# Channel attention's constants made inside a shortened embedding stage

## The diff under test

The embedding's bias comes in as a matmul of its rows with ones. The statistics are read from the sum in PSUM, which is 256 times h, and mean and variance are kept beside it in the same bank. From that one variance ScalarE takes two roots, one for the first norm and one for both norms in a row. VectorE makes the new residual, h plus the first norm, in one pass from PSUM, and ScalarE the second norm in one pass from PSUM. norm_w is multiplied into the qkv weights, and norm_b, through fp32 matmuls with those weights, into the qkv bias; this is done between the tiles, in steps 4 to 14 of the stage. Patches have three buffers and PSUM four; the weights are loaded and split in two parts; the loops are unrolled.

```diff
@@ new function @@
+def attention_constants(nc, ctx, d):
...
+    PARTS = ((slice(0, D), -SCORE * WS), (slice(D, 3 * D), WS))
+    def sync(sp):
+        sp.dma_start(w_raw[:, :, :], d["qkv0_w"]).then_inc(loaded, 16)
+        sp.dma_start(norm_w[:, :], d["norm_wcol"]).then_inc(loaded, 16)
+        sp.dma_start(norm_b[:, :], d["norm_bcol"]).then_inc(loaded, 16)
+        for row in (0, 32):
+            sp.dma_start(bias_raw[row:row + 1, :], d["qkv0_b"]).then_inc(loaded, 16)
+    def scalar(act, j):
+        if j == 4:
+            act.wait_ge(loaded, 80)
+            for n, (part, factor) in enumerate(PARTS):
+                act.activation(norm_ws[:, n, :], norm_w[:, :], ACT.Copy, scale=factor).then_inc(scaled, 1)
+            act.wait_ge(scaled, 2)
+        if 4 <= j < 4 + DC:
+            k = j - 4
+            for n, (part, factor) in enumerate(PARTS):
+                act.activation(c.w_pair[:, HI, k, part], w_raw[:, k, part], ACT.Copy, scale=norm_ws[:, n, k:k + 1]).then_inc(w_hi, 1)
+        if j == 12:
+            act.wait_ge(added, 5)
+            for part, factor in PARTS:
+                act.activation(c.bias_rows[0:1, part], bias[0:1, part], ACT.Copy, scale=factor)
+                act.activation(bias_hi[32:33, part], bias[32:33, part], ACT.Copy, scale=factor).then_inc(rounded, 1)
+    def vector(dve, j):
+        if j == 4:
+            dve.wait_ge(loaded, 80)
+            for k in range(DC):
+                dve.tensor_copy(norm_bs[:, k, :], norm_b[:, k:k + 1].to_broadcast([P, 33])).then_inc(spread, 1)
+            dve.memset(c.bias_rows[:, :], 0.0).then_inc(added, 1)
+        if 6 <= j < 6 + DC:
+            k = j - 6
+            dve.wait_ge(w_hi, 2 * k + 2)
+            for n, (part, factor) in enumerate(PARTS):
+                dve.scalar_tensor_tensor(c.w_pair[:, LO, k, part], w_raw[:, k, part], norm_ws[:, n, k:k + 1], c.w_pair[:, HI, k, part],
+                                         ALU.mult, ALU.subtract)
+        if j == 10:
+            dve.wait_ge(summed, 1)
+            for row in (0, 32):
+                dve.tensor_tensor(bias[row:row + 1, 0:2 * D], c.ps_b[row:row + 1, :], bias_raw[row:row + 1, 0:2 * D], ALU.add).then_inc(added, 1)
+                dve.tensor_tensor(bias[row:row + 1, 2 * D:3 * D], c.ps_v[row:row + 1, 0:D], bias_raw[row:row + 1, 2 * D:3 * D],
+                                  ALU.add).then_inc(added, 1)
+        if j == 14:
+            dve.wait_ge(rounded, 2)
+            for part, factor in PARTS:
+                dve.scalar_tensor_tensor(c.bias_rows[32:33, part], bias[32:33, part], factor, bias_hi[32:33, part], ALU.mult, ALU.subtract)
+    def tensor(pe, j):
+        if j != 8:
+            return
+        pe.wait_ge(spread, DC)
+        for out, part in ((c.ps_b[0:33, :], slice(0, 2 * D)), (c.ps_v[0:33, 0:D], slice(2 * D, 3 * D))):
+            for k in range(DC):
+                mm = pe.matmul(out, norm_bs[:, k, :], w_raw[:, k, part], start=(k == 0), stop=(k == DC - 1))
+        mm.then_inc(summed, 1)
...
@@ embed_and_norm: its new steps (the old ones, go out) @@
-def embed_and_norm(nc, d, keep):
+def embed_and_norm(nc, d, keep, ahead):
...
+        ps_embed = ctx.enter_context(nc.psum_tensor("ps_embed", [P, HELD, 512], F32))
...
+            def load(t):
+                if t >= DEEP:
+                    sp.wait_ge(patches_split, t - DEEP + 1)
+                sp.dma_start(patches[:, t % DEEP, :, :].rearrange("p c t -> p (c t)"),
+                             d["patches"][t]).then_inc(patches_loaded[t % DEEP], 16)
+            sp.dma_start(w_raw[:, 0:HALF, :], d["tok_w"][:, 0:HALF, :]).then_inc(w_loaded[0], 16)
+            load(0)
+            sp.dma_start(w_raw[:, HALF:FC, :], d["tok_w"][:, HALF:FC, :]).then_inc(w_loaded[1], 16)
+            load(1)
+            load(2)
+            ahead.sync(sp)
+            for t in range(3, TILES):
+                load(t)
...
+            def hi(t):
+                act.wait_ge(patches_loaded[t % DEEP], 16 * (t // DEEP + 1))
+                if t >= DEEP:
+                    act.wait_ge(embedded, t - DEEP + 1)
+                act.activation(patches_pair[:, t % DEEP, HI, :, :], patches[:, t % DEEP, :, :], ACT.Copy).then_inc(patches_hi, 1)
+            def root(t):
                 act.wait_ge(h_known, t + 1)
+                for k in range(2):
+                    out = act.activation(std[:, t % 2, k:k + 1], mean_var(t)[:, 1:2], ACT.Sqrt, bias=eps[:, k:k + 1],
+                                         scale=(1.0, 1.0 + EPS)[k])
+                out.then_inc(std_made, 1)
+            def norm(t):
+                if t >= 2:
+                    act.wait_ge(transposed, t - 1)
+                wait_apart(act, residual_made, t + 1, passed)
+                act.activation(n0[:, t % 2, :], held(t), ACT.Identity, bias=shift[:, t % 2, 1:2],
+                               scale=rstd[:, t % 2, 1:2]).then_inc(n0_made, 1)
+            def out_hi(t):
+                act.wait_ge(transposed, t + 1)
+                act.activation(normed_t[:, HI, :, t * P:(t + 1) * P],
+                               ps_t[:, t % 2, 0:D].rearrange("p (c t) -> p c t", c=DC), ACT.Copy).then_inc(t_hi, 1)
+            act.wait_ge(consts_loaded, 32)
+            act.wait_ge(bias_zeroed, 1)
+            act.activation(bias_rows[0:1, :], bias_raw[0:1, :], ACT.Copy, scale=WS)
+            act.activation(bias_hi[32:33, :], bias_raw[32:33, :], ACT.Copy, scale=WS).then_inc(bias_rounded, 1)
+            w_hi_(0)
+            hi(0)
+            w_hi_(1)
+            hi(1)
+            act.wait_ge(ident_made, 5)
+            for j in steps(0, 4):
+                if j + 2 < TILES:
+                    hi(j + 2)
+                if 0 <= j - 1 < TILES:
+                    root(j - 1)
+                if 0 <= j - 2 < TILES:
+                    norm(j - 2)
+                if 0 <= j - 4 < TILES:
+                    out_hi(j - 4)
+                ahead.scalar(act, j)
...
+            for t in range(TILES):
                 pool.wait_ge(patches_hi, t + 1)
+                pool.tensor_tensor(patches_pair[:, t % DEEP, LO, :, :], patches[:, t % DEEP, :, :], patches_pair[:, t % DEEP, HI, :, :],
                                    ALU.subtract).then_inc(patches_split, 1)
...
+            def h_stats(t):
+                dve.wait_ge(embedded, t + 1)
+                dve.bn_stats(stats[:, t % 2, :], held(t)).then_inc(h_summed, 1)
+            def h_mean_var(t):
                 wait_apart(dve, h_summed, t + 1, passed)
+                dve.bn_aggr(mean_var(t), stats[:, t % 2, :]).then_inc(h_known, 1)
+            def invert(t):
+                if t >= 2:
+                    dve.wait_ge(n0_made, t - 1)
                 dve.wait_ge(std_made, t + 1)
+                dve.reciprocal(rstd[:, t % 2, :], std[:, t % 2, :]).then_inc(rstd_made, 1)
+            def shifts(t):
                 dve.wait_ge(rstd_made, t + 1)
+                dve.scalar_tensor_tensor(shift[:, t % 2, :], mean_var(t)[:, 0:1].to_broadcast([P, 2]), -1.0, rstd[:, t % 2, :],
+                                         ALU.mult, ALU.mult).then_inc(shift_made, 1)
+                dve.scalar_tensor_tensor(grow[:, t % 2:t % 2 + 1], unit(t), 1.0, rstd[:, t % 2, 0:1],
+                                         ALU.mult, ALU.add).then_inc(shift_made, 1)
+            def update(t):
+                dve.wait_ge(shift_made, 2 * t + 2)
+                dve.tensor_scalar(residual[:, t, :], held(t), grow[:, t % 2:t % 2 + 1], shift[:, t % 2, 0:1],
+                                  ALU.mult, ALU.add).then_inc(residual_made, 1)
+            def out_lo(t):
                 dve.wait_ge(t_hi, t + 1)
+                dve.tensor_tensor(normed_t[:, LO, :, t * P:(t + 1) * P],
+                                  ps_t[:, t % 2, 0:D].rearrange("p (c t) -> p c t", c=DC),
+                                  normed_t[:, HI, :, t * P:(t + 1) * P], ALU.subtract).then_inc(t_split, 1)
+            dve.memset(bias_rows[:, :], 0.0).then_inc(bias_zeroed, 1)
+            dve.memset(ps_embed[:, :, D + 2:D + 3], 1.0 / WS).then_inc(unit_made, 1)
+            dve.wait_ge(bias_rounded, 1)
+            dve.scalar_tensor_tensor(bias_rows[32:33, :], bias_raw[32:33, :], WS, bias_hi[32:33, :],
+                                     ALU.mult, ALU.subtract).then_inc(bias_made, 1)
+            w_lo(0)
+            w_lo(1)
+            dve.wait_ge(unit_made, 1)
+            for j in steps(1, 5):
+                if 0 <= j - 5 < TILES:
+                    out_lo(j - 5)
+                if 0 <= j - 1 < TILES:
+                    h_stats(j - 1)
+                if 0 <= j - 2 < TILES:
+                    invert(j - 2)
+                if 0 <= j - 1 < TILES:
+                    h_mean_var(j - 1)
+                if 0 <= j - 2 < TILES:
+                    shifts(j - 2)
+                    update(j - 2)
+                ahead.vector(dve, j)
...
+            def embed(t):
+                pe.wait_ge(patches_split, t + 1)
+                if t >= HELD:
```

(157 more changed lines are left out.)

70 lines of the change are left out of this document (7 added, 63 removed).

## The program it belongs to

```python
h = einsum('bnf,df->bnd', patches, W) + b              # 3136 tokens, 768 -> 256
x0 = (h - mean(h)) / sqrt(var(h) + 1e-5)               # _layernorm
n = (x0 - mean(x0)) / sqrt(var(x0) + 1e-5) * norm_w + norm_b
qkv = n @ qkv_w.T + qkv_b                              # 64 images of 49 tokens
w = softmax(einsum('ncq,nck->nqk', q, k * scale), axis=2)
a = einsum('nqk,nck->ncq', w, v)
h = h + a @ proj_w.T + proj_b + x0
# then experts, twelve layers of linear attention and a last block
```

## Baseline

| What the profile shows | us |
|---|---|
| profiled execution, time / span | 2057.41 / 2055.7 |
| first embedding matmul starts | 11.43 |
| last low half of the embedding stage starts | 129.28 |
| qkv weight load issued | 129.97 |
| VectorE busy in 20:40, 60:80, 100:120 | 19.16, 19.74, 19.75 |
| TensorE busy there | 13.56, 14.13, 13.08 |
| granted TensorE clock there, share of full speed | 0.81, 0.84, 0.90 |

### One profiled run, no edit

How to read it: one execution, slowest core, us unless ns; L and a number is a source line. 1 busy time by engine, 2 the same in 40 slices (tenths; PEclk the granted TensorE clock), 3 DMA queues, 4 the chain that set the end, 5 groups by cost and what they waited for, 6 DMA issues and landing times. The chain is left out here.

```text
span 2055.7 us, 70412 instructions
## 1 busy us (share of the span) xinstructions
PE 1746.0 (85%) x29603; PEld 1114.4 (54%) x29604; DVE 1267.6 (62%) x2568; ACT 1083.7 (53%) x1956; POOL 1061.2 (52%) x836
## 2 busy tenths in 40 slices
PE   5659977018999993299999999999999999999967
PEld 4437755017888882055555555555555555555545
DVE  6977769315454645755656656566565656656568
ACT  3336652114444532346666666666666666665444
POOL 4523332540000004567777777777777777777511
PEclk9879998559999996599999999999999999999979
DMA  3253010133222213210000000000000000000001
GB/s 117 85 196 132 2 48 1 63 114 124 82 82 87 87 42 100 67 35 29 3 29 3 29 28 3 28 3 28 3 29 29 3 28 3 28 3 3 3 17 48
DMA packets 40988, 94.61 MB, mean 46 GB/s; under 512 B 5836, under 2 KB 23504, under 8 KB 38674
## 3 DMA queue, kind: packets, MB, share of 16 engines
q1 hardware_dynamic: 35556, 77.45, 10.9%
q0 software_dynamic: 4736, 12.85, 2.0%
q10 hardware_dynamic: 432, 0.39, 0.1%
HBM read 58.76 MB, written 31.92 MB: 44 GB/s over the span
## 5 line engine op out<-in xcount | busy, mean ns | idle before, releaser
L1687 PE MATMUL ps_kv<-layer_w_pair,pair 128*128 128x512 f16 x2304 | 546.1, 380 | 0.0
L1617 DVE SCALAR_TENSOR_TENSOR kv<-ps_kv,kv_b 128x512 f32<-128x512 f32 x384 | 265.4, 691 | 381.2 <-PE ps_kv L1687 366.0
L1514 POOL TENSOR_TENSOR kv_pair<-kv,kv_pair 128x1024 f16<-128x1024 f32 x192 | 410.0, 2136 | 136.1 <-ACT kv_pair L1555 136.0
L1687 PEld LDWEIGHTS ps_kv<-layer_w_pair,pair 128*128 128x128 f16 x2304 | 209.5, 98 | 227.1 <-issue 0.9
L1525 POOL TENSOR_TENSOR outer_pair<-outer,outer_pair 128x1024 f16<-128x1024 f32 x96 | 205.0, 2136 | 129.4 <-ACT outer_pair L1585 129.4
L1555 ACT ACTIVATE kv_pair<-kv 128x1024 f16<-128x1024 f32 x192 | 200.9, 1047 | 128.6 <-DVE kv L1617 128.6
L1585 ACT ACTIVATE outer_pair<-outer 128x1024 f16<-128x1024 f32 x96 | 101.5, 1057 | 230.6 <-DVE outer L1636 230.6
L132 PE MATMUL ps_q_or_x<-pair,layer_w_pair 128*128 128x392 f16 x1152 | 213.5, 334 | 7.2 <-PEq L1212 7.2
L132 PE MATMUL ps_q_or_x<-y_pair,layer_w_pair 128*128 128x392 f16 x1152 | 209.6, 332 | 1.4 <-DVE state L1644 1.2
L1252 POOL MEMSET ident_f<- 128x128 f32 x1 | 0.2, 205 | 344.0 <-POOLq L1025 344.0
L132 PEld LDWEIGHTS ps_q_or_x<-pair,layer_w_pair 128*128 128x128 f16 x1152 | 111.1, 97 | 102.4 <-DVE layer_w_pair L1391 7.6
(11 more groups left out here) (252 smaller groups left out, 2901.3 us busy)
## 6 DMA issues: line engine op xcount, KB each, us to landing
queue<-zeros SPq DMA_DIRECT2D x21, 512.0 KB, 5.8
patches<-in_patches_dram SPq DMA_DIRECT2D x25, 384.0 KB, 3.0
layer_w_raw<-in_qkv_w_dram SPq DMA_DIRECT2D x12, 768.0 KB, 4.2
expert_w_raw<-in_in_w_dram SPq DMA_DIRECT2D x8, 1024.0 KB, 4.8
expert_w_raw<-in_out_w_dram SPq DMA_DIRECT2D x8, 1024.0 KB, 7.4
x_tile<-queue SPq DMA_DIRECT2D x28, 256.0 KB, 2.7
answers<-y_tile SPq DMA_DIRECT2D x27, 256.0 KB, 2.2
answers<-zeros SPq DMA_DIRECT2D x8, 512.0 KB, 5.7
```

Source lines behind the costliest of these rows:

```text
L1514: pool.tensor_tensor(kv_pair[:, parity, j, LO], kv[:, j], kv_pair[:, parity, j, HI], ALU.subtract).then_inc(kv_split, 1)
L1617: dve.scalar_tensor_tensor(kv[:, j, p % BATCH, :], ps_kv[:, p % 2, :], 1.0 / WS, kv_b[:, s, :], ALU.mult, ALU.add).then_inc(kv_copied, 1)
L1687: mm = pe.matmul(ps_kv[:, p % 2, :], x, w_qkv[:, b, m, D:3 * D], start=(n == 0), stop=(n == len(terms) - 1))
```

## Measured

Faster: a run takes 2.3% less time than it did.

The kernel takes 2010.07 us, the median of four runs (2007.63 to 2011.18), against 2057.78 us for the kernel before in the same comparison: a ratio of 0.9767, 95% interval 0.975 to 0.9784, or 47.7 us less. The profiled execution took 2010.04 us, its span is 2008.0 us.

The account below looks back on a forecast made before the run. VectorE was taken to bound the old embedding stage. Start at 8.5 us, 77 us for 25 tiles, 4 for constants and 5 for drain end it near 95 us; attention starts 42 us earlier: 2016 us, range 2004 to 2030.

Parts of the forecast that it names:

- VectorE bounds the old stage: Embedding stage before the change: VectorE works 19.7 to 19.8 of every 20 us, holding attention's first matmul back to 138.9 us.
- The ring of VectorE and ScalarE: New embedding tile: VectorE 2.1 us, ScalarE's norm and eviction 0.76 us, handovers 0.2 us; about 3.1 us, 77 us for 25.
- TensorE at 2.7 us a tile: New embedding tile: 19 matmuls at 0.117 us make 2.2 us, with two transposes at 0.25 us 2.7 us.
- The constants lengthen the stage by 4 us: Embedding stage: making the attention's constants inside the tile steps lengthens it by about 4 us.
- The drain of 5 us: End of the embedding stage: the drain takes about 5 us, and the stage ends near 95 us.
- The attention waits only for GpSimd's fills: Attention's start: only GpSimd's fills, ending some 2 us after the stage, hold it; first matmul near 97 us.
- The other side: Embedding stage: ring pauses keep TensorE at half rate, 5.1 us a tile, kernel about 2066 us; slower was given 0.03.

## Review

### Why the forecast was right, and where its sizes were off

**The main cause.** The time fell because a tile of the embedding stage now takes 2.76 us where it took about 4.6 us, VectorE having been what set both the old time and, with ScalarE, the new one; the attention's first matmul moved from 138.88 to 92.05 us, and with it the end, 47.7 us in all. Forecast were 2016 us, 42 us less, from this cause, and that was right in its mechanism. Steps between kernels that were run show how the 46.8 us are made up, read at that first matmul: keeping VectorE's two norms from standing behind GpSimd, 18.6 us (138.88 to 120.31); dropping the passes for norm_w and norm_b on top, 14.5 us (to 105.85, in one execution); dropping the second set of statistics, moving the norm to ScalarE, the earlier start and the third buffer, the remaining 5.9 us (to 99.96, the changed kernel with the constants made in the attention's stage; this is net of a longer making of them, 15.6 us from the first load in place of 8.9); making the constants between the tiles, 7.9 us (to 92.05). Another order of the steps would share them out otherwise.

**VectorE bounds the old stage.** Right, but not as it was meant. VectorE's 19.2 to 19.8 us busy of every 20 were read as work. They held a wait: the second norm, a pass from SBUF to SBUF, had a median of 1.73 us and took 0.40 us where GpSimd was idle. With the inverse roots read from PSUM, and all passes kept, the norms took 0.47 us beside GpSimd, and the kernel took 2040.77 us against 2062.85 us. TensorE's granted clock rose too in that kernel, but VectorE was still busy 19.2 to 19.7 us of every 20 from 20 to 100 us, and its passes became 18.1 us shorter in all where the attention began 18.6 us earlier, so VectorE's time accounts for the step. The Trainium skill, in "SBUF — State Buffer", section "Who interferes with whom", says that VectorE's fast modes for passes from SBUF to SBUF take the port pair that GpSimd uses and that the later of the two waits for the whole instruction, while a pass with one SBUF operand outside those modes does not meet it; the traces agree, with 1.78 us beside a GpSimd pass of 1.64 us, and 0.47 us in the other form; no run shows the mode or the port itself. The change is free of that wait in its tile passes: the update from PSUM took 543 to 546 ns in all 25 tiles. The forecast never named it, since it priced only the new passes; that cost nothing in the sum, but the reason given for the old time lacked it.

**The ring of VectorE and ScalarE sets the new time of a tile.** Right: with VectorE's low half of the transpose moved behind the statistics, so that VectorE had work while ScalarE's norm and eviction ran, a tile after the constants took 2.29 us and the kernel 2004.15 us. The forecast summed the ring to 3.1 us; that was too long by 0.34 us, 8.5 us over 25 tiles, and it is the main term behind a forecast 6 us too high, partly made up for by the constants and the drain, which were put too short. It added whole lengths, but passes in a row on VectorE overlap: the low half shows 0.42 us and the statistics start 0.34 us after it, the two small passes for the shift and the growth start 0.04 us apart while each shows 0.15 us. In the other direction, update and norm were put at 0.42 and 0.38 us and took 0.54 and 0.56 us. Start to start, the ring is 1.24 us from the low half to the update, 0.65 us to the norm, 0.47 us to the eviction and 0.40 us back: 2.76 us.

**TensorE at 2.7 us a tile.** Too long by 0.4 us: where nothing else held it, embedding and transposes took 2.29 us. The two transposes were put at 0.5 us and take 0.22 us start to start; the 19 matmuls were put at 2.2 us and take 2.07 us.

**The constants lengthen the stage by 4 us.** They cost 5.7 us: with them out, the stage's last low half started at 83.70 us and not 89.37 us. Some of it may again be GpSimd: a split of the qkv weights over 512 columns with both operands in SBUF averaged 1.44 us in the steps, where GpSimd's passes run beside it, and took at most 0.74 us with the constants made in the attention's stage, when GpSimd was done. No run tests this by itself.

**The drain of 5 us,** the time from the last tile's embedding to the end of the stage. Mis-sized too: from the end of the last tile's embedding matmuls, about 79.9 us, to the end of the last low half at 89.8 us it took 9.9 us. TensorE runs tiles ahead, and what it leads by goes round the ring in the drain, where a turn is no shorter for the missing embedding. The 25 tiles with the constants took 71.6 us (8.24 to 79.9) against 81 us in the sum, the drain 5 us more, and so the stage ended at 89.8 us in place of 95.

**The attention waits only for GpSimd's fills.** Right: 2.3 us lie from the end of the embedding stage to the attention's first matmul, and it is released by the last fill. With the constants made there again, by the same passes, it took 15.6 us from the first load, and the kernel 2017.46 us.

**The other side: pauses in the ring would keep TensorE at half its rate, and the kernel at 2066 us.** It did not come: the granted clock was 1.00 from 10 to 80 us, where it had been 0.81 to 0.90 in the stretches read before.

### What to carry to other kernels

An engine that is busy all the time may still be waiting inside its instructions: compare the longest and the shortest of one instruction before pricing its removal, and where VectorE's passes between SBUF tensors run beside GpSimd, try a pass with one operand in PSUM. A removed pass can give less than its shown length, since waits that it covered come to light: here 25 us of passes gave 11.4 us, and 14.5 us with the norms' wait gone. When several engines hand a tile round, add up start to start round the ring, in the profile's rows, and look for a pass that can be moved from the head of a step into its wait. Where data steer later work, read a run that leaves something out at the end of the stage it changes, not in the total.

### What was not expected of the hardware

VectorE's wait for GpSimd moves when the passes around it are taken away. Without the passes for norm_w and norm_b the second norm fell from 1.25 to 0.40 us on average and the first rose from 0.61 to 1.41 us: together 1.86 and 1.81 us, so the wait stayed as large and came up in the other pass.

The granted clock of TensorE rose to 1.00 in the kernel before with the inverse roots in PSUM, though its busy time was about the same. A stretch of it, then the same stretch of the kernel before (busy time and count of matmuls, weight loads, VectorE, ScalarE, GpSimd, then clock, DMA share and GB/s):

```profile
20.00:40.00 20.00, 13.74 (x117) 10.86 (x116) 19.16 (x61) 8.75 (x22) 13.62 (x13) 1.00 0.40 124
```

```profile
20.00:40.00 20.00, 13.56 (x94) 9.96 (x92) 19.16 (x50) 7.00 (x17) 11.70 (x11) 0.81 0.34 112
```

The same busy time held 117 matmuls and transposes at 1.00 and 94 at 0.81, so the work in a stretch had grown with the shorter tiles. The pauses ahead of the transposes differ too, 1.4 us at most from 20 to 90 us in place of 2.4 us. No run tells what of this raised the clock.
